# Relative attention without the fully masked blocks of its first query tile

### What does this kernel compute?

```python
def _L2_attn_ref(x, g_ln, W_q, W_k, W_v, W_g, W_r, xl_u, xl_v, W_o):
    ...
    q = x_tilde @ W_q / tau
    k = x_tilde @ W_k
    v = x_tilde @ W_v
    xl_r = sinusoid_embs(T, D) @ W_r
    scores_ac = jnp.einsum('bik,bjk->bij', q + xl_u, k)
    scores_bd = jnp.einsum('bik,jk->bij', q + xl_v, xl_r)
    scores_bd = rel_shift(scores_bd)
    scores = scores_ac + scores_bd
    keep = jnp.tril(jnp.ones((T, T), dtype=bool))
    scores = scores - jnp.asarray(INFTY_APPROX, x.dtype) * jnp.logical_not(keep)
    w = jax.nn.softmax(scores, axis=-1)
    wv = jnp.einsum('bij,bjv->biv', w, v)
    wv = wv * jax.nn.silu(x_tilde @ W_g)
    return wv @ W_o
```

### What was edited?

For the first query tile of a sequence the scores, the mask, the maximum, the exponential and its row sum now go over the first 128 keys, where they went over 256; the mask product of both tiles covers the diagonal block alone and comes last in its group, where it came first. Three blocks are transposed and copied out of PSUM, where there were four, and three value products are made, where there were four. The maximum, one instruction over both tiles before, is two.

```diff
--- before.py
+++ after.py
@@ -1510,28 +1510,28 @@
                     b0, b1, b2, b3 = rel_banks(s)
                     dve_did("ap", s)
                     for t in range(2):
-                        o = b0[:, t * 256:(t + 1) * 256]
                         here = slice(t * P, (t + 1) * P)
-                        mm(o, identb[:, :], maskb[:, t, :], start=True, stop=False)
-                        mm(o, half(qu, s)[:, here], half(kk, s), start=False, stop=False)
-                        ins = mm(o, half(ap, s)[:, here], R("pos"), start=False, stop=True)
+                        keys = (t + 1) * P
+                        o = b0[:, t * 256:t * 256 + keys]
+                        mm(o, half(qu, s)[:, here], half(kk, s)[:, 0:keys], start=True, stop=False)
+                        mm(o, half(ap, s)[:, here], R("pos")[:, 0:keys], start=False, stop=False)
+                        ins = mm(o[:, t * P:keys], identb[:, :], maskb[:, t, t * P:keys], start=False, stop=True)
                     ins.then_inc(r_pe, 1)
                 for s in range(2):
                     b0, b1, b2, b3 = rel_banks(s)
                     act_did("exp", s)
-                    for j in range(2):
-                        for t in range(2):
-                            ins = nc.tensor.transpose(b1[:, j * 256 + t * P:j * 256 + (t + 1) * P],
-                                                      Pm[:, 2 * s + t, j * P:(j + 1) * P], ident)
+                    for k, (j, t) in enumerate(((0, 0), (0, 1), (1, 1))):
+                        ins = nc.tensor.transpose(b1[:, k * P:(k + 1) * P], Pm[:, 2 * s + t, j * P:(j + 1) * P], ident)
                     ins.then_inc(r_pe, 1)
                 for s in range(2):
                     b0, b1, b2, b3 = rel_banks(s)
                     dve_did("PT", s)
                     act_did("silu", s)
                     for t in range(2):
-                        for j in range(2):
-                            ins = mm(b2[:, t * 256:(t + 1) * 256], PTs[:, 2 * s + j, t * P:(t + 1) * P],
-                                     vs[:, 2 * s + j, :], start=(j == 0), stop=(j == 1))
+                        for j in range(t + 1):
+                            k = t + j
+                            ins = mm(b2[:, t * 256:(t + 1) * 256], PTs[:, 2 * s + k // 2, k % 2 * P:(k % 2 + 1) * P],
+                                     vs[:, 2 * s + j, :], start=(j == 0), stop=(j == t))
                     ins.then_inc(r_pe, 1)
                 for s in range(2):
                     b0, b1, b2, b3 = rel_banks(s)
@@ -1576,13 +1576,16 @@
                 for s in range(2):
                     b0, b1, b2, b3 = rel_banks(s)
                     pe_did("scores", s)
-                    g.tensor_reduce(neg_max[:, 2 * s:2 * s + 2], tiles(b0), AX_X, ALU.max, negate=True).then_inc(r_dve, 1)
+                    g.tensor_reduce(neg_max[:, 2 * s:2 * s + 1], b0[:, 0:P], AX_X, ALU.max, negate=True)
+                    g.tensor_reduce(neg_max[:, 2 * s + 1:2 * s + 2], b0[:, 256:512], AX_X, ALU.max,
+                                    negate=True).then_inc(r_dve, 1)
                 for s in range(2):
                     b0, b1, b2, b3 = rel_banks(s)
                     dve.wait_ge(r_act, rel_at(i, "act", f"exp{s}"))
                     own.inc(g.reciprocal(row_rec[:, 2 * s:2 * s + 2], row_sum[:, 2 * s:2 * s + 2]))
                     pe_did("PT", s)
-                    g.tensor_copy(PTs[:, 2 * s:2 * s + 2, :], tiles(b1)).then_inc(r_dve, 1)
+                    g.tensor_copy(PTs[:, 2 * s:2 * s + 2, :].rearrange("p t n -> p (t n)")[:, 0:3 * P],
+                                  b1[:, 0:3 * P]).then_inc(r_dve, 1)
                 own.wait(dve)
                 for s in range(2):
                     b0, b1, b2, b3 = rel_banks(s)
@@ -1622,7 +1625,8 @@
                     b0, b1, b2, b3 = rel_banks(s)
                     act.wait_ge(r_dve, rel_at(i, "dve", f"max{s}"))
                     for t in range(2):
-                        ins = g.activation(Pm[:, 2 * s + t, :], b0[:, t * 256:t * 256 + 256], ACT.Exp,
+                        keys = (t + 1) * P
+                        ins = g.activation(Pm[:, 2 * s + t, 0:keys], b0[:, t * 256:t * 256 + keys], ACT.Exp,
                                            bias=neg_max[:, 2 * s + t:2 * s + t + 1],
                                            accum_out=row_sum[:, 2 * s + t:2 * s + t + 1])
                     ins.then_inc(r_act, 1)
```

### Where does the old version spend its time?

One profiled execution on the slowest core, in us unless ns is written; L12 is line 12 of the kernel. 1 busy time (PEld: TensorE's weight loads), 2 busy tenths in 40 slices (PEclk: granted clock), 3 DMA queues, 4 the chain that ended last, 5 costly groups with the idle time before them and its releaser, 6 DMA issues. The chain is left out here.

```text
span 1129.6 us, 27385 instructions
## 1 busy us (share of the span) xinstructions
PE 919.3 (81%) x9844; PEld 667.6 (59%) x9850; DVE 766.2 (68%) x1898; ACT 635.7 (56%) x1076; POOL 382.5 (34%) x571
## 2 busy tenths in 40 slices
PE   3489997966699998964898889769999999984293
PEld 1445654854477777962577577546666556543293
DVE  5589984546688874746736644678998899856152
ACT  2068886743177775642143445438888888872161
POOL 1256540541566631650001000045433443300452
PEclk9589999886599998987999999969999999996597
DMA  9400000323000001336000000000000000000123
GB/s 380 167 13 12 16 4 8 87 80 154 14 14 27 26 8 39 86 88 218 0 1 0 1 0 0 1 1 2 2 2 1 2 2 2 2 1 5 53 66 98
DMA packets 30375, 47.50 MB, mean 42 GB/s; under 512 B 4384, under 2 KB 26400, under 8 KB 29648
## 3 DMA queue, kind: packets, MB, share of 16 engines
q1 hardware_dynamic: 25312, 35.89, 9.6%
q0 software_dynamic: 4960, 10.20, 2.8%
HBM read 34.83 MB, written 17.25 MB: 46 GB/s over the span
## 5 line engine op out<-in xcount | busy, mean ns | idle before, releaser
L912 ACT ACTIVATE work<-ring 128x1024 f32<-128x1024 f32 (+1 forms) x256 | 249.4, 974 | 72.6 <-PE ring L649 50.8
L808 DVE TENSOR_REDUCE mrow<-ring 128x4 f32<-128x1024 f32 x192 | 233.7, 1219 | 32.5 <-PE ring L612 32.5
L1450 POOL DMA_INDIRECT token_out<-work,row_no x91 | 89.0, 978 | 141.4 <-DVE work L1326 80.3
L682 PE MATMUL bank<-work,Vaug 128*32 128x256 f32 (+1 forms) x2048 | 132.2, 371 | 1.6 <-DVE work L829 1.2
L513 POOL CAST Z<-work 128x512 bf16<-128x512 f32 (+1 forms) x122 | 81.4, 667 | 110.8 <-DVE work L479 85.2
L1271 PE MATMUL ring<-work 128*128 128x128 f32 x612 | 92.5, 293 | 2.2 <-DVE work L1316 1.2
L1271 PEld LDWEIGHTS ring<-work 128*128 128x128 f32 x612 | 81.2, 204 | 8.9 <-DVE work L1316 5.9
L594 PE MATMUL ring<-identb,Z 128*128 128x128 bf16 x1024 | 74.1, 231 | 13.5 <-DVE Z L510 13.3
L901 ACT ACTIVATE work<-bank 128x512 bf16<-128x512 bf16 x128 | 76.7, 599 | 11.7 <-PE bank L636 11.7
L682 PEld LDWEIGHTS bank<-work,Vaug 128*32 128x32 f32 x2048 | 63.9, 109 | 31.8 <-issue 3.8
L594 PEld LDWEIGHTS ring<-identb,Z 128*128 128x128 bf16 x1024 | 63.3, 104 | 26.2 <-DVE Z L510 15.1
(11 more groups left out here) (331 smaller groups left out, 2057.2 us busy)
## 6 DMA issues: line engine op xcount, KB each, us to landing
work<-sorted_in SPq DMA_DIRECT2D x91, 64.5 KB, 1.9
region_b<-in_pack SPq DMA_DIRECT2D x1, 4747.5 KB, 13.9
region_a<-in_pack SPq DMA_DIRECT2D x1, 4242.0 KB, 12.3
region_a<-in_pack SPq DMA_DIRECT2D x1, 3598.0 KB, 14.2
region_b<-in_pack SPq DMA_DIRECT2D x1, 3332.5 KB, 22.3
xT<-token_out SPq DMA_DIRECT2D x12, 256.0 KB, 4.1
sorted_in<-in_unused_rows SPq DMA_DIRECT2D x1, 2515.5 KB, 34.1
sorted_in<-in_unused_rows SPq DMA_DIRECT2D x1, 1870.5 KB, 27.3
```

Source lines behind the costliest of these rows:

```text
L682: ins = nc.tensor.matmul(bank6[32 * j:32 * j + 32, g * SEQ + from_q:(g + 1) * SEQ], Vaug[:, b % 2, t, 32 * head:32 * head + 32], PT[:, PT_ ...
L808: g.tensor_reduce(mrow[:, p, :], ring[:, s:s + 2, :].rearrange("p h (t n) -> p (h t) n", t=2), AX_X, ALU.max).then_inc(red_done, 1)
L912: g.activation(PT[:, PT_SLOT[p], :].rearrange("p (h n) -> p h n", h=2)[:, :, 0:width], ring[:, s:s + 2, 0:width], ACT.Exp, scale=SC).then_ ...
L1450: nc.gpsimd.indirect_dma_start(token_out, bass.IndirectOffsetOnAxis(row_no[:, j:j + 1], 0), TILE[m]["y"][:, j, :], None).then_inc(rows_out ...
```

### How fast was the old version?

| | before |
|---|---|
| time, median of 3 runs | 1129.42 us (1129.41 to 1130.93) |
| profiled execution, its own time | 1131.54 us |
| its span in the profile | 1129.6 us |
| TensorE matmuls busy in the span | 919.3 us (81%) |
| VectorE busy | 766.2 us (68%) |
| ScalarE busy | 635.7 us (56%) |
| mean granted TensorE clock | 0.908 of full speed |

### What happened to the run time?

Run time stayed within half a per cent, down by 0.48%.

The changed program took 1124.76 us (median of 20 runs) where the program before took 1130.65 us (20 runs beside them). The ratio is 0.9952, with a 95% interval of 0.9940 to 0.9964: faster by 0.48%, or 5.4 us (4.1 to 6.8). The forecast was 1121.1 us with a range of 1118.5 to 1124.5. A few disturbed runs of either program are left out of every ratio. The profiled execution after took 1126.37 us, with a span of 1124.5 us.

What follows compares the result with a forecast made beforehand. The prediction took the engine-to-engine chain in the relative attention's four 20.86 us iterations as the bound; its terms summed to 2.1 us an iteration, 8.4 us over four, for 1121.1 us, range 1118.5 to 1124.5.

Steps and rivals of the forecast that it cites:

- the starting figure: Whole program: the time before the change from which the forecast gain was taken off, 1129.5 us.
- the change acts on the chain: Relative attention: the engine-to-engine chain sets each 20.86 us iteration, and narrowing work on it saves 2.1 us per iteration.
- no other chain takes over: Relative attention: the first sequence's exponentials would end about when the second's scores now end, so its chain costs nothing.
- The value products: Relative attention: two of eight value products, 3.62 us together, go, saving 0.9 us an iteration.
- maximum and exponentials: Relative attention: two smaller maximum instructions for one of 0.69 us count as even; shorter exponentials save 0.1 us an iteration.
- the transposes: Relative attention: one of four transposes behind the last exponential goes, saving 0.15 us an iteration.
- The term for the scores: Relative attention, scores of both sequences (4.08 us): halved score and mask products save 0.85 and 0.2 us, less 0.1.
- four halved score products: Relative attention: each two-pass product over half the keys is about 0.2 us shorter, 0.85 us an iteration.
- four halved mask products: Relative attention: mask products, each a quarter as long as a score product, are halved, saving 0.2 us an iteration.
- a weight load: Relative attention: f32 weights load ahead of the first score product, where the mask product stood, costing 0.1 us an iteration.
- The clock behind the stage: Stretch from 745 us, at 0.70 of full speed: moving it may cost or give some microseconds; none summed.
- The rival that the forecast named: Thinner TensorE work drops the clock for another long stretch, giving back about 8 us, for 1129.5 us; slower 0.03, within 0.2% 0.07.

Runs made afterwards that it cites:

- a second one: The changed program run again unaltered, beside a padded one and the program before: 1124.19 us, ratio 0.9951 (0.9935 to 0.9966).
- The filled program: The changed program with 27 idle matmuls, 9 ending the fold phase and 18 behind the last attention's first projections: 1120.99 us, ratio 0.9909 to the program before.

### Why was the prediction partly right and where it failed?

The main cause of the measured outcome: leaving out the masked blocks shortens each of four iterations of the relative attention from 20.86 to 18.91 us, 7.8 us in all, and in the profiles about 1.5 us of that is given back at the head of the last attention, a later phase, where the clock of TensorE falls earlier. 7.8 less 1.5 is 6.3 us, inside the measured intervals of 4.1 to 6.8 us in the first comparison and 3.8 to 7.3 in a second one. So of the 8.4 us forecast 3.0 are missing: 0.6 in the stage, 1.5 at the clock, and 0.9 that aren't told apart from the spread. The time itself lay 3.7 us above the 1121.1 forecast, as the starting figure was low too: the forecast counted from 1129.5 us, by three runs of the program before, where the 20 runs beside the changed program gave 1130.65.

**That the change acts on the chain, and that no other chain takes over: right.** With the norm ahead of it the stage took 95.17 us before, and 87.37 and 87.36 in the profiles of two runs of the changed program: 7.8 us. With both programs ended behind the stage the final store is issued 7.82 us earlier, counted from that norm. The value products gained 0.87 us an iteration (0.9 forecast), maximum and exponentials 0.17 (0.1), the transposes 0.11 (0.15).

**The term for the scores: too large.** The forecast took 0.85 us for four halved score products and 0.2 for four halved mask products, less 0.1 for a weight load, so 0.95 us an iteration; 0.80 was measured (4.11 to 3.31). All of it came from the first query tile. For the second, where only the mask product was halved, nothing came: here is TensorE's timeline for that tile in the program before, with the weight load (PEld) that follows the mask product,

```profile
666.93 0.27 PE L1515 MATMUL ring<-maskb,identb 128*128 128x256 bf16 x1
666.93 0.30 PEld L1516 LDWEIGHTS ring<-work 128*128 128x128 f32 x2
667.04 0.59 PE L1516 MATMUL ring<-work 128*128 128x256 f32 x2
...
667.47 0.60 PE L1517 MATMUL ring<-region_a,work 128*128 128x256 f32 x2
...
667.90 0.27 PE L1515 MATMUL ring<-maskb,identb 128*128 128x256 bf16 x1
```

and after:

```profile
664.23 0.65 PE L1516 MATMUL ring<-work 128*128 128x256 f32 x2
...
664.71 0.60 PE L1517 MATMUL ring<-region_a,work 128*128 128x256 f32 x2
664.93 0.10 PEld L1518 LDWEIGHTS ring<-maskb,identb 128*128 128x128 bf16 x1
665.15 0.22 PE L1518 MATMUL ring<-maskb,identb 128*128 128x128 bf16 x1
665.15 0.30 PEld L1516 LDWEIGHTS ring<-work 128*128 128x128 f32 x2
665.20 0.44 PE L1516 MATMUL ring<-work 128*128 128x128 f32 x2
```

The tile takes 0.97 us both times (666.93 to 667.90, 664.23 to 665.20). The mask product gives up 0.06 us (0.11 to 0.05 until the next starts), and the f32 product behind a mask product takes 0.05 more until the next (0.43 to 0.48). The weight load of that f32 product starts together with the mask product and takes 0.30 us for its two passes, as before; a product so short no longer hides it. That reading is argued from the rows, no run isolated it. Over four iterations the term for the scores makes 0.6 us, the size of the difference between the 8.4 us forecast for the stage and the 7.8 measured. The Trainium skill, "TensorE: Matmul & The Clock Gate", section "LDWEIGHTS (loading the stationary operand)", puts a load's time down to the columns of the weights; by its formula an estimate for 128 columns is 107 ns. The trace agrees for the bf16 load of L1518, 0.10 us, but not for the f32 loads of L1516, which took 0.19 us each (the two overlap); there the measured figure counts.

**The clock behind the stage: named, but counted as zero.** The forecast said that moving the stretch behind the stage might cost or give some microseconds and put nothing in the sum. It cost. In three profiles of the changed program, two of it as it is and one with 7.9 us of idle matmuls (products whose result nobody reads) behind the stage, the first projection of the last attention took 1.95 to 2.07 us, as the clock fell to its lower level, in place of 1.13 in the program before, and the stretch of norm, fold and last attention took 295.00 to 295.10 us, in place of 293.54. With 27 idle matmuls in TensorE's waits there, nine ahead of the projections and 18 behind, the projection took 1.13 us again, the stretch 291.87, and the changed program 1120.99 us. The same idle matmuls gained nothing clear of noise in the program before (1132.14 us, ratio 0.9997). The Trainium skill says of the clock gate, on the same page in "Part 1: The HAM clock gate", section "What's actually happening", that "the default state is throttled, and activity releases the throttle". The filled program agrees, with the full clock through that head (1.00 from 729.21 to 736.51 us). The rival that the forecast named, thinner work that drops the clock for another long stretch and gives back 8 us, didn't come: the changed stage ran at 1.00 throughout, and the stretch that ran at 0.70 before ran at 0.75.

Why the clock falls earlier there, and whether the change brings it about, stays open. With the 7.9 us of idle matmuls behind the stage the last attention began at 736.11 us, near its 736.69 before, and the clock still fell as it began; places nearer than those 0.58 us weren't tried. Chance isn't ruled out either. There is one profile only of the unaltered program before, and ahead of the stage, where the two executions do the same work, its clock fell in one and not in the other: behind a wait of 2.92 us each time, a row of the program's own idle matmuls ran at the full clock in the whole program before (from 536.42 us), and began at the lower one when that program was ended behind the stage (from 534.33 us). A window of the whole program:

```profile
537.00:538.00 1.00, 0.94 (x6) 0.25 (x4) 0.83 (x3) 0.00 (x0) 0.00 (x0) 1.00 0.00 0
```

And one of the program ended behind the stage:

```profile
535.00:536.00 1.00, 1.00 (x3) 0.30 (x2) 0.82 (x4) 0.00 (x0) 0.00 (x0) 0.50 0.00 0
```

Against chance alone speak the times of many runs: the 27 idle matmuls took the changed program's ratio to the program before from 0.9952 to 0.9909, some 4.9 us, give or take 2.8, and left the program before where it was (0.9997, 0.9980 to 1.0014).

**The rest is spread.** Ahead of the changed stage both programs are the same, and the norm there began at 624.43 to 627.37 us in eight profiles. The last stretch of routing and experts took 114.18 us before, 115.78 and 115.41 after, but 114.49 in the changed program with idle matmuls behind the stage and 116.08 in the program before with idle matmuls at the head: its length doesn't follow the change. A range of 1118.5 to 1124.5 us, laid around the full gain of the stage, left too little room above for this, the starting figure and the clock; the time of 1124.76 us fell just outside.

### What carries over to other kernels?

Read step by step along its chain, the gain within the changed stage was forecast well here, 8.4 us for a measured 7.8. What the program gains also needs the stretch behind it: where TensorE waits there and the clock falls to half, look at what lies just ahead of the fall, since an earlier fall slows work on the chain (here 1.5 us), and forecast a part of the gain as at risk. One profile of the kernel before doesn't tell how often the clock falls at a place; take several. In a run of alternating products, take the saving of a narrowed one from start to start of its neighbours, not from its columns.

### What did the runs show of the hardware that wasn't expected?

Halving a bf16 mask product from 256 to 128 columns between f32 products gained nothing (0.97 us for the group both times). With 7.9 us of idle matmuls issued straight behind the changed stage, the clock still fell to its lower level as the projections of the last attention began 14.8 us later (721.31 to 736.11), after a wait of TensorE of 2.2 us; with nine idle matmuls just ahead of those projections, and eighteen behind, it stayed at the upper one. The same work behind the same wait of 2.92 us ran at 1.00 in one execution and began at 0.50 in another.
